# Low products of 48 chunks deferred behind the next chunk's high products, in a GNN layer on one core

**Profile.** One profiled execution on the slowest core, in us unless ns is written; L12 is line 12 of the kernel. 1 busy time (PEld: TensorE's weight loads), 2 busy tenths in 40 slices (PEclk: granted clock), 3 DMA queues, 4 the chain that ended last, 5 costly groups with the idle time before them and its releaser, 6 DMA issues.

```text
span 730.2 us, 8421 instructions
## 1 busy us (share of the span) xinstructions
PE 725.9 (99%) x3178; PEld 597.8 (82%) x3178; DVE 675.5 (93%) x600; ACT 542.5 (74%) x404; POOL 56.9 (8%) x35
## 2 busy tenths in 40 slices
PE   9999999999999999999999999999999999999998
PEld 6888888888888888888888888888888888888886
DVE  6999999999999999998999999999999999999995
ACT  6888878788877888877777676677666766677763
POOL 0000000000000000001010220112202122012200
PEclk9999999999999999999999999999999999999999
DMA  9999999999999999997999999999999999999991
GB/s 370 420 418 422 420 419 401 394 393 410 384 416 402 393 399 384 400 402 313 422 418 395 403 386 387 379 392 392 383 383 385 396 364 404 380 389 386 386 388 63
DMA packets 43784, 281.83 MB, mean 386 GB/s; under 512 B 5376, under 2 KB 5888, under 8 KB 10976
## 3 DMA queue, kind: packets, MB, share of 16 engines
q1 hardware_dynamic: 42544, 277.37, 95.9%
q0 software_dynamic: 1200, 3.93, 1.3%
HBM read 277.02 MB, written 4.26 MB: 385 GB/s over the span
## 4 chain that ended last, share of the span: by engine, by line
PE 98%; DVE 1%; issue 1%; DVEq 0%
PE bank L489 31%; PE bank L477 31%; PE bank L481 31%; PE bank L525 1%; PE bank L468 1%; DVE a_lo L337 1%; PE bank L519 0%; PE bank L502 0%; PE bank L518 0%; PE bank L501 0%; PE bank L517 0%; PE bank L500 0%; DVE strip_sb L458 0%; DVE base L396 0%; DVE base L391 0%
## 5 line engine op out<-in xcount | busy, mean ns | idle before, releaser
L337 DVE TENSOR_TENSOR a_lo<-raw,a_hi 128x2048 fp32r<-128x2048 f32 (+1 forms) x270 | 587.8, 2190 | 38.7 <-PE bank L489 33.0
L247 ACT CAST a_hi<-raw 128x2048 fp32r<-128x2048 f32 (+1 forms) x270 | 488.8, 1816 | 159.6 <-PE bank L489 132.7
L477 PE MATMUL bank<-a_hi,h_hi 128*128 128x512 f32 x1018 | 275.1, 389 | 0.0
L481 PE MATMUL bank<-a_hi,h_lo 128*128 128x512 f32 x1018 | 274.6, 389 | 0.0
L489 PE MATMUL bank<-a_lo,h_hi 128*128 128x512 f32 x1018 | 272.9, 390 | 0.1
L489 PEld LDWEIGHTS bank<-a_lo,h_hi 128*128 128x128 f32 x1018 | 190.9, 188 | 40.9 <-DVE a_lo L337 1.0
L477 PEld LDWEIGHTS bank<-a_hi,h_hi 128*128 128x128 f32 x1018 | 191.1, 188 | 40.1 <-issue 0.5
L481 PEld LDWEIGHTS bank<-a_hi,h_lo 128*128 128x128 f32 x1018 | 191.1, 188 | 39.8
L231 POOL PARTITION_BROADCAST base<-base x16 | 48.2, 3013 | 447.2 <-DMA base<-norms 335.9
L255 ACT ACTIVATE h<-base,shift,rstd 128x128 f32<-128x128 f32 x64 | 28.1, 485 | 1.0 <-DVE shift L368 1.0
L238 POOL DMA_DIRECT2D out<-strip_sb x15 | 8.5, 566 | 199.6 <-DVE strip_sb L409 199.6
(11 more groups left out here) (42 smaller groups left out, 104.9 us busy)
## 6 DMA issues: line engine op xcount, KB each, us to landing
raw<-adj_in SPq DMA_DIRECT2D x256, 1024.0 KB, 7.3
base<-x_in SPq DMA_DIRECT2D x16, 256.0 KB, 7.7
strip_sb<-x_t_in SPq DMA_DIRECT2D x16, 256.0 KB, 7.1
out<-strip_sb POOLq DMA_DIRECT2D x15, 256.0 KB, 7.0
base<-norms SPq DMA_DIRECT2D x16, 4.0 KB
out<-strip_sb SPq DMA_DIRECT2D x2, 128.0 KB, 1.7
w<-w_t_in SPq DMA_DIRECT2D x2, 64.0 KB, 6.4
norms<-rstd SPq DMA_DIRECT2D x1, 32.0 KB, 5.9
```

Source lines behind the costliest of these rows:

```text
L247: nc.scalar.copy(a_hi[:, c % HI, part], raw[:, c % RAW, part]).then_inc(hi_ready, 1)
L337: nc.vector.tensor_tensor(a_lo[:, c % LO, part], raw[:, c % RAW, part], a_hi[:, c % HI, part].bitcast(F32), ALU.subtract).then_inc(lo_read ...
L477: nc.tensor.matmul(bank[:], h_hi[:, tile, :], a_hi[:, c % HI, n * BANK:(n + 1) * BANK], start=start, stop=False)
L481: nc.tensor.matmul(bank[:], h_lo[:, tile, :], a_hi[:, c % HI, n * BANK:(n + 1) * BANK], start=False, stop=False)
```

**Timings so far.**

- median of 3 runs: 732.89 us (732.79 to 733.45)
- the profiled execution's own time: 732.2 us, its span 730.2 us
- PE matmuls: 725.9 us busy (99%), x3178
- DVE: 675.5 us busy (93%)
- ACT: 542.5 us busy (74%)
- granted TensorE clock: 1.00
- chain that ended last: PE 98%, DVE 1%, issue 1%
- HBM traffic: 385 GB/s over the span

**Computes.**

```python
h = jnp.maximum(_layernorm(x, axis=-1), 0.0)      # x: (8192, 128), eps 1e-5
neigh = adj @ h                                   # adj: (8192, 8192)
x = x + (h @ W[:, :128].T + neigh @ W[:, 128:].T + b)
```

**Modification.** For chunks 16 to 63 PE issues the low products of a chunk only after the high products of the next chunk. ACT may overwrite an `a_hi` buffer once the high products that read it are done (new semaphore `high_used`) and DVE has read it, and no longer waits for the low products. The root and the inversion of each batch of rows (batch 4 and later) come one chunk later. The store of scales and shifts is issued at chunk 123 in place of 122, and its read back at chunk 127, in place of right behind the store.

```diff
-INVERT_AT = {2: 5, 3: 12, 4: 19} | {i: 2 * BATCHES[i][0] - 5 for i in range(5, len(BATCHES))}
+INVERT_AT = {2: 5, 3: 12, 4: 20} | {i: 2 * BATCHES[i][0] - 4 for i in range(5, len(BATCHES))}
...
-NORMS_AT = 122
+NORMS_AT = 123
+ROW_AT = 127
...
+DEFERRED = range(16, 64)
...
                     sp.wait_ge(norm_ready, len(BATCHES))
                     for n, place in enumerate((rstd, shift)):
                         sp.dma_start(norms[n, :].rearrange("(p t) -> p t", p=P), place[:]).then_inc(norms_stored, 16)
+                if c == ROW_AT:
                     sp.wait_ge(norms_stored, 2 * 16)
                     load_row(0)
...
                 act.wait_ge(raw_loaded[c % RAW], loads(c))
-                if c >= HI:
-                    act.wait_ge(chunk_used, c - HI + 1)
+                if c > HI:
+
+                    act.wait_ge(high_used, c - HI)
+                    act.wait_ge(lo_ready, count(c - HI))
                 nc.scalar.copy(a_hi[:, c % HI, part], raw[:, c % RAW, part]).then_inc(hi_ready, 1)
...
                     for n in range(first, last):
                         tile, bank, _, _ = terms[n]
-                        nc.tensor.matmul(bank[:], h_lo[:, tile, :], a_hi[:, c % HI, n * BANK:(n + 1) * BANK],
-                                         start=False, stop=False)
+                        mm = nc.tensor.matmul(bank[:], h_lo[:, tile, :], a_hi[:, c % HI, n * BANK:(n + 1) * BANK],
+                                              start=False, stop=False)
+                mm.then_inc(high_used, 1)
...
                 high(c, terms)
                 if c < len(WHOLE):
                     whole(c, terms)
-                low(c, terms)
+                if c - 1 in DEFERRED:
+                    low(c - 1, before)
+                if c not in DEFERRED:
+                    low(c, terms)
+                before = terms
```

More of the change, by code:

```diff
@@ L156, in graph_layer @@
         lo_ready = sem("lo_ready")
+        high_used = sem("high_used")
         chunk_used = sem("chunk_used")
```

**After the run.** Change in run time: +0.56%.

The changed kernel took 736.92 us (median, 736.71 to 737.39), against 732.89 us before: a ratio of 1.0056, 95% interval [1.0045, 1.0067]. It is 4.0 us slower. The profiled execution took 737.39 us, the top of its range, with a span of 735.4 us. The profiled execution of the kernel before took 732.2 us, 0.7 us under its median, so the two traces are 5.2 us apart where the medians are 4.0 us apart.

The account below looks back on a forecast made before the run. The prediction took PE to bound the kernel and summed 732.9 + 4.5 (waits for `h_lo`) + 0.3 (entering) - 1.0 (regained waits) = 736.7 us, between 734.9 and 738.3.

Parts of the forecast that it names:

- What bounds the kernel: Whole kernel: PE, on 98% of the chain at full granted clock, one chunk every 2.72 us, no slack.
- The shift of DVE: Before six chunks: `a_lo` writes move 2.72 us later against 2.06 us slack, leaving PE idle 0.66 to 0.9 us.
- One slack for all six places: The 2.06 us between `h_lo` and PE's weight load, read at chunk 64, applied to chunks 24, 32, 40, 48, 56, 64.
- The sum: Waits for `h_lo` before chunks 24, 32, 40, 48, 56 and 64: 6 x 0.75 = 4.5 us lost.
- Entering the deferred stretch: Chunk 17: high products want their weight at 53.33 us, cast ended at 53.62; some 0.3 us lost once.
- The gain of at most 1.0 us: PE's three waits for `a_lo`, about half in the deferred stretch, half behind stored scales: at most 1.0 us regained.
- The total: Whole kernel: 736.7 us predicted, between 734.9 and 738.3; chance of slower 0.82.
- The other side: DVE's shift is absorbed, `h_lo` ready in time, only regained waits remain: 732.0 us; no chance of its own given.

**Why the prediction was right.**

The main cause of the measured 4.0 us: with low products deferred, VectorE (DVE) gets each `a_lo` buffer (the low part of a chunk of the matrix) back one chunk later, so the `h_lo` (the low part of four tiles of h) that is queued behind that `a_lo` is ready after TensorE (PE) wants it. PE's weight loads stand idle 0.84 to 0.92 us before six chunks. With the wait for `h_lo` moved behind the four products that don't read it, and nothing else changed, the kernel took 732.87 us in place of 736.92 (732.65 before, on the same chip as the 732.87).

Point by point:

- **What bounds the kernel** (PE, at full clock, one chunk each 2.72 us, no slack to win time back): it held. The waits showed up in the time. With chunks 16 to 39 deferred, which leaves three waits, the kernel took 734.42 us, with all 48 deferred and six waits 736.92, with none deferred 732.29.
- **The shift of DVE** (one chunk, 2.72 us, against 2.06 us of slack, so 0.66 us idle, up to 0.9 with the later inversion): it held. The waits were 0.84 to 0.92 us with the later inversion. With the old time of the inversion all six were 0.78 us; before chunk 40 DVE then started its `a_lo` 0.27 us after the products of the chunk began, in place of 0.42. The wait overstates the loss a little, since the four weight loads behind it run closer together (0.76 us in place of 0.87). By the starts of the chunks the loss at chunk 24, behind a wait of 0.85 us, is 76.61 - 70.43 - 2 x 2.72 = 0.74 us.
- **One slack for all six places** (2.06 us, read before chunk 64): this was read at one place and isn't so at the others. Before the change the slack was 1.21 us at chunk 24, 1.71 at chunk 32, 1.97 at chunk 40 and 2.05 to 2.06 at the last three. The kernel before, around the start of chunk 24:

```profile
68.39 1.07 PE L477 MATMUL bank<-a_hi,h_hi 128*128 128x512 f32 x4
...
69.53 2.27 DVE L337 TENSOR_TENSOR a_lo<-raw,a_hi 128x2048 fp32r<-128x2048 f32 x1
...
71.72 0.68 DVE L378 TENSOR_TENSOR h_lo<-h,h_hi 128x512 fp32r<-128x512 f32 x1
...
73.61 0.87 PEld L477 LDWEIGHTS bank<-a_hi,h_hi 128*128 128x128 f32 x4
```

Here DVE started its `a_lo` 1.14 us after the products at whose start it is released, and not 0.28 us as before chunk 64: it was behind with its own work. With this slack the subtraction gives 2.72 - 1.21 = 1.51 us, and the wait was 0.85. In the changed kernel DVE started 0.36 to 0.43 us after its release at all six places, so it was no longer as late and its start moved by less than a chunk. The slack of chunk 64 gave the right size because there DVE started at its release.

- **The sum** of 6 x 0.75 = 4.5 us for these waits: the trace lacks 21 matmuls of 0.226 us in the stretch, 4.7 us, and that holds two short waits for casts too (0.21 and 0.16 us). Moving the wait gave back 4.05 us, or 3.8 us by the kernels before that ran beside each. With three parts in the stretch each cost 0.7 us.
- **Entering the deferred stretch** (0.3 us lost once, as the cast of chunk 17 is needed 0.9 us earlier): the wait was 0.40 us, and one of 0.21 us followed three chunks later. But a wait of 0.37 us for the `a_lo` of chunk 18 was gone. From the start of chunk 16 to that of chunk 21, with the four deferred products (0.91 us) counted in, the changed kernel took 64.77 + 0.91 - 51.74 = 13.94 us, and the kernel before 65.45 - 51.51 = 13.94 us. So in the traces the loss on entering and the gain of the wait that went cancelled.

The changed kernel's weight loads at the entry:

```profile
53.92 0.77 PEld L484 LDWEIGHTS bank<-a_hi,h_hi 128*128 128x128 f32 x4 [0.40 <-ACT a_hi L254]
...
62.16 0.75 PEld L484 LDWEIGHTS bank<-a_hi,h_hi 128*128 128x128 f32 x4 [0.21 <-ACT a_hi L254]
```

- **The gain of at most 1.0 us** (waits for `a_lo` in the deferred stretch, and the one behind the stored scales): this step missed in part. The three waits were 0.17, 0.37 and 0.49 us, and the first stands at 40 us, ahead of the deferred stretch, which can't remove it; it was 0.24 us after the change. The one of 0.37 us went, but the high products of chunk 20 then waited 0.21 us for a cast that had itself waited 1.36 us for its load. The one behind the scales, 0.49 us, went. With no chunk deferred and the rest kept, the whole difference was -0.4 us with an interval of the ratio from 0.9986 to 1.0005, so the gain of the moved store isn't shown in the time.
- **The total** (736.7 us, measured 736.92): that it came within 0.2 us is in part luck. Without the gain of 1.0 us, which was taken in full, the same sum is 737.7 us. From the start of chunk 21 to that of chunk 64, which holds the six waits and the one of 0.16 us, the traces differ by (186.50 - 64.77) - (182.41 - 65.45) = 4.8 us, more than the 4.5 us predicted. The two profiled executions are 5.2 us apart and the medians 4.0: the one before was 0.7 us under its median, the one after 0.5 us over, and why isn't shown.
- **The other side** (DVE's shift is absorbed, 732.0 us) did not happen. DVE started 0.26 to 0.28 us after its release before the last three of the six chunks in the kernel before, so it could not run earlier there. Before the first three it had started 1.14, 0.63 and 0.37 us after its release, and of this it took up a part of the shift; the waits were there all the same.

Two other explanations fell with the same runs. Had the matrix come too late because DVE frees the load buffers later, moving the wait for `h_lo` could not have given the time back. Casts do wait longer for loads in the changed kernel, 21.6 us between 66 and 190 us in place of 2.7, but with the wait moved they still waited 22.4 us, and PE felt only tenths of it. Had the later inversion been the cause, the deferral alone would have been cheap; it took 736.98 us. With the later inversion kept and no chunk deferred, the kernel took 732.29 us.

Left open: whether `h_lo` made ahead of the `a_lo` on DVE would do as well as the moved wait; this wasn't tried. The single wait of 0.73 us for `a_lo` at 225 us, in the changed kernel's profiled execution only, is not explained; it may be part of why that execution is 0.5 us over the median.

**What to carry to other kernels.**

When a consumer's order changes, follow each semaphore that it signals to everything queued on the engine that waits for it, not only to the buffer it guards: here the `a_lo` buffer itself was ready in time, and the small operation behind it in VectorE's queue was not. The test costs one subtraction: the slack of the last result before its reader, in the trace before, against the shift. Take the slack where the engine starts at its release: with 2.06 us from such a place the answer was 0.66 us (0.78 measured with the rest of the change left out), with 1.21 us from a place where the engine ran late it would have been 1.51. A wait for several operands at the head of a group can stand ahead of the one product that needs the late operand; 0.91 us of products that didn't need it hid the whole delay.

**What the runs showed of the hardware.**

- A busy share of 99% for PE stood beside some 5 us of stalls: busy time even rose with them, 725.9 to 727.4 us for the same 3178 matmuls. The number of matmuls in a window (575 against 554) told the loss, the share did not.
- Six stalls of PE of under 1 us each left the granted clock at 1.00 from 60 to 190 us.
- With weights changed for each product of 128x512, PE starts one each 0.226 us in steady stretches (443 from 400 to 500 us of the kernel before), with a weight load of 188 ns beside each. The Trainium skill, TensorE: Matmul & The Clock Gate, Back-to-back issue gap, gives some 131 ns as sustained and about 216 ns as an isolated gap for 512 columns. The trace stands near the second and far from the first, and the measured 0.226 us is what counts here.
